# Causal convolution and residual sums moved from VectorE to f32 products on TensorE

### Which function is being tuned?

```python
xn = layernorm(x)
u  = rmsnorm(xn) * norm1_w
uc = causal_conv(u, dw_kernel) + dw_bias       # 4 taps, each channel by itself
uc = uc @ pw_w.T + pw_b                        # 16 heads of 64
dt, B, C = projections(uc)                     # dt through softplus
h  = exp(dt * A) * h + (dt * uc) * B           # scan over time, 48 states
y  = sum_s(h * C) @ out_proj_w.T + out_proj_b
x1 = xn + y
h2 = rmsnorm(x1) * norm2_w
s  = x1 + (silu(h2 @ gate_w.T) * (h2 @ up_w.T)) @ down_w.T
g  = silu(int8_quantized_product(xn, ffn_w))
out = x + s * g
```

### What does the change do?

The convolution becomes four f32 products per 128 channels: a diagonal matrix of each tap's weights times the shifted input, summed in PSUM. GpSimd builds the diagonal matrices once (8 blocks of 128 x 512 f32), they are stored to memory, and each front unit loads them again through two buffers `kdb`. ScalarE moves the sum out with the bias. The two residual sums become a further product with the identity (`idf`) and with twice the identity (`id2`), in f32, in the same PSUM group as the bf16 product before; ScalarE moves these out too. The last addition (x + s*g) moves from GpSimd to VectorE, one output block later, and the output stores move with it. The diff, cut to its core:

```diff
     def q_front(q, u):
...
+        for o in range(8):
+            yield 34 + o
+            if o >= 2:
+                q.wait_ge(s["mm"], Q0[ph] + 24 + o - 1)
+            else:
+                q.wait_ge(s["kd_st%d" % (1 - o)], 64)
+                q.wait_ge(s["kd_st%d" % o], 64)
+            q.dma_start(out=sl(kdb, (o % 2) * 512, 512), in_=g_kd[o]
+                        ).then_inc(s["kd_ld%d" % (o % 2)], 16)
...
     def t_front(t, u):
...
         for o in range(8):
+            yield 39 + o
+            q = q0 + 24 + o
+            if o == 0:
+                t.wait_ge(s["halo"], 2 * u + 1)
+                done(t, q0 + 20)
+                done(t, q0 + 21)
+            t.wait_ge(s["kd_ld%d" % (o % 2)], 16 * (4 * u + o // 2 + 1))
+            t_free(t, q)
+            for k in range(4):
+                ins = t.matmul(out=bank(q),
+                               lhsT=sl(kdb, (o % 2) * 512 + k * 128, 128),
+                               rhs=FA(VT + o * VW + k), start=(k == 0),
+                               stop=(k == 3))
+            ins.then_inc(s["mm"], 1)
+        for o in range(8):
             yield 50 + o
...
     def t_out(t, u):
...
             for k in range(8):
-                ins = t.matmul(out=bank(q),
-                               lhsT=sl(wst, w_slot(w) + k * 128, 128),
-                               rhs=BA(Y_ + k * 512), start=(k == 0),
-                               stop=(k == 7))
-            ins.then_inc(s["mm"], 1)
+                t.matmul(out=bank(q), lhsT=sl(wst, w_slot(w) + k * 128, 128),
+                         rhs=BA(Y_ + k * 512), start=(k == 0), stop=False)
+            n = 8 * u + o
+            t.wait_ge(s["xn_ld%d" % (o % 2)], 16 * (n // 2 + 1))
+            t.matmul(out=bank(q), lhsT=idf.ap(), rhs=FA(A2 + (o % 2) * 512),
+                     start=False, stop=True).then_inc(s["mm"], 1)
...
+            t.matmul(out=bank(q), lhsT=id2.ap(), rhs=FA(X1 + o * 512),
+                     start=False, stop=True).then_inc(s["mm"], 1)
...
     def a_front(a, u):
...
         for o in range(8):
-            yield 38 + o
...
-            if o >= 2:
-                a.wait_ge(s["conv"], 24 * u + 6 * (o // 2))
-            a.activation(out=FA(CA + (o % 2) * 512), in_=FA(VT + o * VW),
-                         func=AF.Identity, scale=sl(kcol, 4 * o, 1),
-                         bias=col(C_DWB + o)).then_inc(s["tap0"], 1)
+            q = q0 + 24 + o
+            yield 40 + o
+            a.wait_ge(s["mm"], q + 1)
+            a.activation(out=BA(UC + o * 512), in_=bank(q), func=AF.Identity,
+                         bias=col(C_DWB + o)).then_inc(s["ev%d" % (q % 2)], 1)
...
     def a_out(a, u):
         q0 = Q0[("O", u)]
         for o in range(8):
-            yield 11 + o
+            q = q0 + o
+            yield o + 1
+            a.wait_ge(s["mm"], q + 1)
+            a.activation(out=FA(X1 + o * 512), in_=bank(q), func=AF.Identity,
+                         bias=col(C_OB + o)).then_inc(s["ev%d" % (q % 2)], 1)
...
         for o in range(8):
+            q = q0 + 41 + 2 * o
+            yield DN + 3 * o + 1
+            a.wait_ge(s["mm"], q + 1)
+            if o >= 2:
+                a.wait_ge(s["og"], 2 * (8 * u + o - 1))
+            a.activation(out=FA(D2 + (o % 2) * 512), in_=bank(q), func=AF.Copy,
+                         scale=0.5).then_inc(s["ev%d" % (q % 2)], 1)
             yield DN + 3 * o + 4
...
     def v_front(v, u):
...
-        for o in range(0, 8, 2):
-            yield 40 + o, True
-            for k in range(1, 4):
-                for e in range(2):
...
-                    v.scalar_tensor_tensor(
-                        out=ca if k < 3 else BA(UC + (o + e) * 512),
-                        in0=FA(VT + (o + e) * VW + k),
-                        scalar=sl(kcol, 4 * (o + e) + k, 1), in1=ca,
-                        op0=ALU.mult, op1=ALU.add).then_inc(s["conv"], 1)
...
     def v_out(v, u):
...
-            v.scalar_tensor_tensor(out=FA(X1 + o * 512), in0=bank(q),
-                                   scalar=col(C_OB + o),
-                                   in1=FA(A2 + (o % 2) * 512), op0=ALU.add,
-                                   op1=ALU.add
-                                   ).then_inc(s["ev%d" % (q % 2)], 1)
...
-            v.scalar_tensor_tensor(out=FA(D2 + (o % 2) * 512), in0=bank(q),
-                                   scalar=0.5, in1=FA(X1 + o * 512),
-                                   op0=ALU.mult, op1=ALU.add
-                                   ).then_inc(s["ev%d" % (q % 2)], 1)
...
+            if o:
+                p = (o - 1) % 2
...
+                v.tensor_tensor(out=FA(G2 + p * 512), in0=FA(F2 + p * 512),
+                                in1=FA(A2 + p * 512), op=ALU.add
+                                ).then_inc(s["o_add"], 1)
...
     def g_expand(g):
...
+            g.tensor_tensor(
+                out=sl(kdb, (o % 2) * 512, 512).rearrange(
+                    "p (a b) -> p a b", a=4),
+                in0=AP(idf, 0, [[128, 128], [0, 4], [1, 128]]),
+                in1=AP(kcol, 4 * o, [[32, 128], [1, 4], [0, 128]]),
+                op=ALU.mult).then_inc(s["kd"], 1)
...
-    def g_out(g, u):
...
-            g.tensor_tensor(out=FA(G2 + (o % 2) * 512),
-                            in0=FA(F2 + (o % 2) * 512),
-                            in1=FA(A2 + (o % 2) * 512), op=ALU.add
-                            ).then_inc(s["o_add"], 1)
```

More of the change, by code:

```diff
@@ L75, in build @@
     g_bcw = dint("g_bcw", [12, 128, 1024], BF16)
+    g_kd = dint("g_kd", [8, 128, 512], F32)
     g_dt = dint("g_dt", [NC, DH, H, TN], F32)
@@ L96, in build @@
     wst = sbt("wst", [128, 4 * 2048], BF16)
+    kdb = sbt("kdb", [128, 2 * 512])
     idf = sbt("idf", [128, 128])
+    id2 = sbt("id2", [128, 128])
     idb = sbt("idb", [128, 128], BF16)
@@ L134, in build @@
         0, 8, 40, 48, 56, 64, 72, 80, 88)
-    X_, VN, QF, VT, CA, XS = 0, 2048, 3072, 4096, 8224, 9248
+    X_, VN, QF, VT, XS = 0, 2048, 3072, 4096, 9248
     SA, SR, DTS, XH = 0, 1024, 2048, 4096
@@ L153, in build @@
              + [("O", 6), ("O", 7)])
-    NPROD = {"F": 52, "O": 57, "P": 16}
+    NPROD = {"F": 60, "O": 57, "P": 16}
     NLOAD = {"F": 28, "O": 40, "P": 0}
-    LEN = {"F": 92, "O": 106, "P": 44}
-    USES = {"F": [24 + o for o in range(28)],
+    LEN = {"F": 92, "O": 108, "P": 44}
+    USES = {"F": [32 + o for o in range(28)],
             "O": ([o for o in range(8)] + [10 + 2 * o for o in range(16)]
@@ L214, in q_setup, with q_taps @@
                     ).then_inc(s["xp_ld"], 16)
+    def q_taps(q):
+        for o in range(8):
+            q.wait_ge(s["kd"], o + 1)
+            q.dma_start(out=g_kd[o], in_=sl(kdb, (o % 2) * 512, 512)
+                        ).then_inc(s["kd_st%d" % (o % 2)], 16)
     def q_expand(q):
@@ L292, in q_front @@
                             ).then_inc(s["x_ld%d" % i], 16)
+        if u == 0:
+            q_taps(q)
+        for o in range(8):
[7 more added lines that the diff above has]
+                        ).then_inc(s["kd_ld%d" % (o % 2)], 16)
         if u == 0:
@@ L379, in q_out @@
             q_load(q, w0 + 25 + 2 * o, g_fq[o], 0, 1024)
[L380 to L383, removed]
+            if o >= 5:
+                q_out_store(q, u, b, t0, o - 5)
+        for o in range(3, 8):
+            yield DN + 3 * o + 12
             q_out_store(q, u, b, t0, o)
@@ L535, in t_front @@
         for o in range(8):
+            yield 39 + o
[12 more added lines that the diff above has]
+            ins.then_inc(s["mm"], 1)
+        for o in range(8):
             yield 50 + o
-            q, w = q0 + 24 + o, w0 + o
+            q, w = q0 + 32 + o, w0 + o
             t.wait_ge(s["ws%d" % (w % 4)], 16 * (w // 4 + 1))
@@ L541, in t_front @@
                 if o == 0:
-                    t.wait_ge(s["conv"], 24 * u + 6 * (k // 2) + 6)
+                    done(t, q0 + 24 + k)
                 ins = t.matmul(out=bank(q),
@@ L549, in t_front @@
             yield 61 + kk
-            q, w = q0 + 32 + kk, w0 + 8 + kk
+            q, w = q0 + 40 + kk, w0 + 8 + kk
             t.wait_ge(s["ws%d" % (w % 4)], 16 * (w // 4 + 1))
@@ L554, in t_front @@
                 if kk == 0:
-                    done(t, q0 + 24 + k)
+                    done(t, q0 + 32 + k)
                 ins = t.matmul(out=bank(q),
@@ L614, in t_out @@
                     done(t, q0 + 10 + 2 * k)
[L615 to L619, removed]
+                t.matmul(out=bank(q), lhsT=sl(wst, w_slot(w) + k * 128, 128),
+                         rhs=BA(MID + k * 512), start=(k == 0), stop=False)
+            t.matmul(out=bank(q), lhsT=id2.ap(), rhs=FA(X1 + o * 512),
+                     start=False, stop=True).then_inc(s["mm"], 1)
             q, w = q + 1, w + 1
@@ L645, in tensor_program @@
         t.wait_ge(s["c_ld"], 80)
-        t.wait_ge(s["consts"], 7)
+        t.wait_ge(s["consts"], 8)
         t_expand(t)
@@ L675, in a_expand @@
                          ).then_inc(s["r_ev"], 1)
```

(84 more changed lines are left out.)

### Where does the old version spend its time?

The page is one execution under the profiler, slowest core; times in us unless marked ns, Lnnn a source line. Parts: engine busy times, 40 slices in busy tenths (PEclk is TensorE's granted clock), DMA queues, the critical chain, the costliest instruction groups (busy, mean ns, idle before and its releaser), DMA issues.

```text
span 5958.4 us, 50339 instructions; the slowest of 8 cores (5922.2 to 5958.4 us)
## 1 busy us (share of the span) xinstructions
PE 3038.1 (51%) x9743; PEld 1088.3 (18%) x9936; DVE 5125.7 (86%) x3161; ACT 2767.8 (46%) x4009; POOL 3429.9 (58%) x1660
## 2 busy tenths in 40 slices
PE   2443353533356556354546556444446656533388
PEld 1211111200012122121112212111112212100033
DVE  1269988899899999999989999999979999999733
ACT  4546565544433333656544444656643343334321
POOL 2036665677666656657556666666645666677600
PEclk9665665755577777566777866576677666555588
DMA  7544556421244344343344444344344344212244
GB/s 109 101 124 88 94 119 84 120 60 47 51 104 99 111 101 110 77 105 83 83 118 96 124 97 113 79 95 92 80 115 97 101 113 104 74 47 51 64 159 149
DMA packets 300015, 571.96 MB, mean 96 GB/s; under 512 B 59520, under 2 KB 116992, under 8 KB 299072
## 3 DMA queue, kind: packets, MB, share of 16 engines
q1 hardware_dynamic: 298432, 551.96, 38.0%
q0 software_dynamic: 1280, 16.78, 2.8%
HBM read 502.57 MB, written 99.63 MB: 101 GB/s over the span
## 4 chain that ended last, share of the span: by engine, by line
DVE 42%; issue 19%; PE 13%; ACT 11%; DMA 9%; POOL 3%; SPq 1%; DVEq 1%; ACTq 0%; POOLq 0%
DVE hb L1143 32%; DVE wb L1126 7%; ACT pa L906 4%; PE pg L615 4%; PE pg L602 4%; POOL mb L1249 3%; DMA dur<-g_du 2%; DMA wst<-g_op 2%; DMA g_xn<-fa 2%; PE pg L556 1%; PE pg L626 1%; DMA g_du<-ba 1%; PE pg L543 1%; DMA wst<-g_pw 1%; DMA wst<-g_bcw 1%
## 5 line engine op out<-in xcount | busy, mean ns | idle before, releaser
L1249 POOL TENSOR_TENSOR mb<-hb,bcl 128x1024 bf16<-128x1024 f32 x1536 | 3287.2, 2143 | 2166.4 <-DVE wb L1126 1709.7
L906 ACT ACTIVATE pa<-dtr,cols 128x1024 f32<-128x1024 f32 x1536 | 1714.6, 1117 | 2483.7 <-DVE hb L1143 2456.1
L639 PE MATMUL py<-mb,sel 128*128 128x512 bf16 x3005 | 1209.8, 517 | 1716.2 <-POOL mb L1249 1432.6
L1143 DVE TENSOR_TENSOR_SCAN hb<-pa,cy,wb 128x1024 f32<-128x1024 f32 x768 | 1755.7, 2329 | 0.7 <-DVE wb L1126 0.4
L1143 DVE TENSOR_TENSOR_SCAN hb<-pa,wb 128x1024 f32<-128x1024 f32 x768 | 1706.8, 2268 | 7.2 <-ACT cy L912 4.4
L1126 DVE TENSOR_TENSOR wb<-dur,bcl 128x3072 bf16<-128x3072 bf16 x512 | 964.7, 1884 | 91.6 <-DMA dur<-g_du 91.5
L639 PEld LDWEIGHTS py<-mb,sel 128*128 128x128 bf16 x3072 | 287.4, 110 | 2537.4 <-issue 2469.9
L602 PE MATMUL pg<-ba,wst 128*128 128x512 bf16 x2007 | 617.6, 473 | 210.3 <-DVE fa L1078 196.1
L615 PE MATMUL pg<-ba,wst 128*128 128x512 bf16 x1005 | 322.8, 490 | 159.8 <-DVE fa L1092 152.3
L556 PE MATMUL pg<-ba,wst 128*128 128x512 bf16 x1251 | 334.8, 418 | 128.3 <-ACT fa L852 68.6
L602 PEld LDWEIGHTS pg<-ba,wst 128*128 128x128 bf16 x2048 | 232.5, 116 | 593.4 <-issue 538.0
(11 more groups left out here) (95 smaller groups left out, 2280.3 us busy)
## 6 DMA issues: line engine op xcount, KB each, us to landing
dtr<-g_dt SPq DMA_DIRECT2D x256, 512.0 KB
dur<-g_du SPq DMA_DIRECT2D x256, 256.0 KB
wst<-g_gu SPq DMA_DIRECT2D x128, 512.0 KB, 9.2
wst<-g_dn SPq DMA_DIRECT2D x64, 512.0 KB, 3.7
wst<-g_bcw SPq DMA_DIRECT2D x96, 256.0 KB, 4.3
fa<-x SPq DMA_DIRECT2D x32, 512.0 KB, 8.2
g_xn<-fa SPq DMA_DIRECT2D x32, 512.0 KB, 14.7
wst<-g_pw SPq DMA_DIRECT2D x64, 256.0 KB, 8.8
```

The lines of the kernel that those rows point to most:

```text
L639: i = t.matmul(out=sl(py, hf * 512, 512), lhsT=sl(sel, d8 * 128, 128), rhs=sl(mb, (J % 4) * TN + hf * 512, 512), start=first, stop=last, s ...
L906: a.activation(out=sl(pa, (J % 2) * TN, TN), in_=sl(dtr, (dd % 2) * TN, TN), func=AF.Exp, scale=col(C_A + ti)).then_inc(s["exp"], 1)
L1143: v.tensor_tensor_scan(out=sl(hb, (J % 3) * TN, TN), data0=sl(pa, (J % 2) * TN, TN), data1=sl(wb, (g % 2) * 3072 + (j % 3) * TN, TN), init ...
L1249: g.tensor_tensor(out=sl(mb, (J % 4) * TN, TN), in0=sl(hb, (J % 3) * TN, TN), in1=sl(bcl, ((c % 2) * 12 + 6 + ti) * TN, TN), op=ALU.mult). ...
```

### How long did it take before?

| | |
|---|---|
| time, median of 3 (lowest to highest) | 5961.57 us (5961.39 to 5972.52) |
| profiled execution, its own time | 5959.92 us |
| its span on the slowest core | 5958.4 us |
| VectorE (DVE) busy | 5125.7 us, 86% |
| GpSimd (POOL) busy | 3429.9 us, 58% |
| TensorE (PE) busy | 3038.1 us, 51% |
| ScalarE (ACT) busy | 2767.8 us, 46% |
| chain that ended last, largest shares | DVE 42%, issue 19%, PE 13%, ACT 11%, DMA 9% |

### What did the forecast say?

The prediction took VectorE to set the pace in the loop over the four time chunks. From 5961 us it took 158 gained in the loop, added 60 of stall there and 60 outside: 5923 us, range 5830 to 6030.

### Faster or slower?

The kernel now needs 1.0% more time.

The change made the kernel slower: 6022.52 us (median of 4 runs, 6003.99 to 6047.67) against 5961.48 us, a ratio of 1.0102 with a 95% interval of 1.0053 to 1.0151. The forecast was 5923 us. A second comparison of the same pair, on the chip of the last experiments, gave 1.0073 (1.0034 to 1.0113), so the size is some 0.7 to 1%.

What follows compares the result with a forecast made beforehand.

Steps and rivals of the forecast that it cites:

- gain 158 us of VectorE's work: In the scan loop: VectorE loses convolution and both residual sums, takes over the last addition, gate products quicken; 158 us gross.
- lose 60 us to stalls: In the loop: tap products and loads through two buffers stall each of six front units 10 us, 60 us.
- the stretches outside it lose 60 us: Outside the loop nothing hides: about 20 us more per two front units, 10 per two output units, 60 us.
- the 20 us for each of the two units ahead of the loop: Ahead of the loop: nothing hides the work, about 20 us more for each of two front units.
- The forecast's remark that nearly all of VectorE's idle time lay outside the loop: VectorE, 86% busy over the span, has nearly all its idle time before and behind the loop.
- The prediction's strongest rival: In the loop: ScalarE's in-order waits for tap products stall scans 30 us a unit, about 6040 us; chance of slower 0.34.
- 1.56 us for an f32 product: On TensorE: an f32 product of this width is two records of 0.78 us, 1.56 us.
- half of their excess back: Two gate products, 1.29 and 1.21 us against 0.74 for like operations: ScalarE frees the bank, about 25 us back.
- where the forecast had 0.73: Last addition moved from GpSimd to VectorE: 48 in the loop at about 0.73 us, 35 us.
- the forecast gave 20 us in all: Behind the loop: 10 us more for each of two output units, where nothing hides the work.

Runs made afterwards that it cites:

- the last experiments: Against the changed kernel, first two units' convolution back on VectorE, taps stored early: 5945.66 us, ratio 0.9991; beside it the change again, unaltered: 6004.23 us, 1.0073.

### Why was the forecast wrong?

The forecast had the loop over the scans gain 158 us of VectorE's work, lose 60 us to stalls, and the stretches outside it lose 60 us: 5923 us in all. It named the right places and made two of its terms too small, and together they turned the sign: the 20 us for each of the two units ahead of the loop, and the 60 us of stall inside it. The loop gained 38 us instead of 98 (5261 to 5223), the stretch ahead of it grew by 72 us instead of 40, and the stretch behind it by 21 to 29 instead of 20.

**The main cause of the slowdown is the stretch ahead of the scan loop.** It is the largest loss: nothing hides its work, and it grew from 354 to 426 us, and to 414 in a second profile. With the convolution of the first two units put back on VectorE, and the tap blocks stored early in the setup, the loop started at 352 us and the ratio to the kernel before was 0.9991 (0.9956 to 1.0026), where the change had 1.0073 on that chip. The step that failed here is the 20 us for each of the two units: the prediction named no setup. On core 5 the first unit lost 51 us and the second 28 (the input load of the second unit moved from 193.3 to 244.6 us; from there to the first scan it is 189 instead of 161 us). In the first, the tap blocks wait from 28 to 106 us in GpSimd's two buffers for an in-order queue, and the expansion of two other weights and the pointwise weights then wait behind them. Storing the taps first started the loop 13 to 25 us earlier, but the ratio (1.0111, 1.0063 to 1.0159) could not show it. The rest, as the timelines read and no run tested, is the plain order of load, f32 product, then weights: the products take about 30 us a unit where VectorE's convolution took 20, and the weights now queue behind the last tap load.

**The gross gain in the loop was right.** Forecast 158 us; VectorE's busy time between the first and the last scan fell from 4943 to 4765 us on core 5, by 178. The forecast's remark that nearly all of VectorE's idle time lay outside the loop was not: before the change 322 of some 810 us lay inside it on that core.

**The stall in the loop was the larger error.** Forecast 60 us; VectorE's idle time inside the loop rose by 139 us on core 5, and its waits before scans alone from 4 to 169 us. So the loop gained 60 us less than forecast, where the stretch ahead of it missed by 32. The stall has two sources, and the forecast had only the first. One is the tap loads: without reloading the taps (two blocks of them kept for all products, none of which was left out), the loop took 5125 instead of 5223 us, 98 less or 16 for each of the six units, where the forecast had 10. That kernel's ratio was 0.9938 (0.9906 to 0.9969), though its first two units still had their products on TensorE and its loop began at 399 us: so the slowdown needed both losses, and taking out either one ended it. Issuing the first two loads of a unit early gave back 47 of these 98 us; in the unit looked at, the third load then stood behind a slow issue in the queue. The other source is ScalarE. It moves the first residual sum out in the order of its program, so it cannot go on to the next exponential before TensorE has the sum. With the sums alone changed it waited 140 us for them inside the loop on one core, and scans waited 75 us on another. The prediction's strongest rival, that ScalarE's in-order waits for the tap products would starve the scans by 30 us a unit, had a mechanism that acts here, but the 16 us a unit above are about half of that, and the loop still gained. The Trainium skill, page "PSUM — Partial Sum Buffer", section "Engine vs sequencer instructions", says that ScalarE's, VectorE's and GpSimd's queues are strictly first in, first out; the trace agrees, with a 17.6 us wait of ScalarE followed by a 14.8 us gap on VectorE.

**The products' pace was not the main stall.** The forecast took 1.56 us for an f32 product, from a line where single products stand among waits. Four of them back to back take 3.4 us, 0.86 us each; the records run from 590 to 1193 ns, with a median of 592. Taking them at this pace without loads cost less than VectorE's convolution: 5125 us of loop with the taps not reloaded against 5206 with the convolution on VectorE.

**The gate products sped up more than forecast.** The forecast expected half of their excess back, 25 us in the loop. Their means fell from 1.29 and 1.21 to 0.68 and 0.84 us. TensorE's wait for VectorE to free the bank (152 us before) is gone, and so is GpSimd's own addition; the addition that VectorE took over averages 0.87 us, where the forecast had 0.73. No run here took these two apart. The Trainium skill, page "SBUF — State Buffer", section "SBUF: two separate sides", has VectorE and GpSimd share one port pair as an exclusive lock: an operation with two SBUF inputs and a GpSimd operation that reads SBUF block each other for their whole length. The rows agree as far as they go: in the kernel before, the operation with the mean of 1.29 us took 2.6 us at worst and 0.69 at the median.

**Behind the loop** the forecast gave 20 us in all, and the stretch grew from 314 to 343 us in the first profile and 335 in the second: 32 products with the identity, two records each, now stand where TensorE is the busiest engine (284 of 335 us on core 5). That term was about right. So the sums and the last addition together are a gain, 55 us in the loop less 20 behind it, and alone they gave a ratio of 0.9957 (0.9926 to 0.9987).

### What carries over to other kernels?

Work moved off the busiest engine is worth its time only where that engine sets the pace: cost the stretches ahead of and behind the main loop separately, with the one-time setup, since nothing hides there what the loop would. A load put into an in-order queue comes as late as what stands in front of it allows, so ask what stands ahead of it, not how long it takes to land. And before a move-out is given to an idle engine, look at what else that engine must deliver in order: ScalarE was busy 47% of the time and still held up the scans.

### What did the runs show of the hardware?

An f32 product of 128 x 512 shows as two records. In a chain of four the records are 590 to 593 ns long, four products take 3.4 us, 0.86 us each. TensorE's mean granted clock over the profile is about 0.70 before and 0.72 after, on the die with the higher clock. A tap load of 256 KB landed in 3.0 us at the median, but in one front unit of the loop the one that opened the products came 20 us after TensorE was ready for it, and 12 of these were over before it was even issued (736.4 to 748.6 us). The issue of one load in the queue, 0.59 us at the median, took 11.1 us there and up to 16.6 us elsewhere on that core.
